# Context keys of one batch projected before the last q chunk, with squares summed on ScalarE, two rotations on VectorE, and a new order at the start of attention

**Trace summary.** The page is one execution under the profiler, slowest core; times in us unless marked ns, Lnnn a source line. Parts: engine busy times, 40 slices in busy tenths (PEclk is TensorE's granted clock), DMA queues, the critical chain, the costliest instruction groups (busy, mean ns, idle before and its releaser), DMA issues. The chain is left out here.

```text
span 870.9 us, 13003 instructions
## 1 busy us (share of the span) xinstructions
PE 841.3 (97%) x4356; PEld 708.3 (81%) x4356; DVE 614.9 (71%) x1241; ACT 477.9 (55%) x904; POOL 355.7 (41%) x423
## 2 busy tenths in 40 slices
PE   7999998899999999999999998999899999999998
PEld 5787786688888888888888887788799989999975
DVE  6559896577767666766767785644368599999955
ACT  4473342466666665666666676421241588888840
POOL 2276767535345253535344231000102365554333
PEclk9999999999999999999999999999999999999999
DMA  8325433611312222221210643653122434222426
GB/s 300 114 94 208 158 134 94 179 47 43 96 43 70 73 57 75 57 79 38 79 43 23 168 128 93 178 145 115 66 104 90 145 123 171 74 74 73 149 88 194
DMA packets 70530, 93.20 MB, mean 107 GB/s; under 512 B 30928, under 2 KB 46016, under 8 KB 68416
## 3 DMA queue, kind: packets, MB, share of 16 engines
q1 hardware_dynamic: 60608, 72.42, 26.5%
q0 software_dynamic: 8848, 18.11, 6.8%
q10 hardware_dynamic: 1008, 1.84, 0.6%
HBM read 102.63 MB, written 27.58 MB: 150 GB/s over the span
## 5 line engine op out<-in xcount | busy, mean ns | idle before, releaser
L892 POOL TENSOR_SCALAR probs<-probs,row_inv 112x487 f32<-112x487 f32 x128 | 86.7, 690 | 162.5 <-DVE row_inv L1023 162.5
L958 ACT ACTIVATE probs<-bank,neg_bias,rq 112x487 f32<-112x487 f32 x128 | 97.0, 758 | 65.5 <-DVE neg_bias L1039 65.3
L1030 DVE CUSTOM_DVE_ANT_0 bank<-bank,mask 112x487 f32<-112x487 f32 x128 | 85.2, 665 | 5.0 <-PE bank L216 4.3
L1013 DVE TENSOR_TENSOR p_t_lo<-bank,p_t_hi 125x448 fp32r<-125x448 f32 x128 | 79.0, 617 | 11.5 <-ACT p_t_hi L935 10.0
L935 ACT ACTIVATE p_t_hi<-bank 125x448 fp32r<-125x448 f32 x128 | 69.2, 541 | 19.8 <-PE bank L1118 19.8
L214 PE MATMUL bank<-wctx_hi,ctx_t_hi 128*125 128x512 f32 x192 | 78.2, 407 | 1.1 <-DVE k_tok L981 0.7
L1118 PEld LDWEIGHTS bank<-ident,probs 112*125 112x125 f32 x512 | 72.0, 188 | 5.3
L215 PE MATMUL bank<-wctx_lo,ctx_t_hi 128*125 128x512 f32 x192 | 76.0, 396 | 0.0
L216 PE MATMUL bank<-wctx_hi,ctx_t_lo 128*125 128x512 f32 x192 | 75.7, 394 | 0.0
L1118 PE MATMUL bank<-ident,probs 112*125 112x112 f32 x512 | 74.4, 271 | 0.0
L1894 DVE TENSOR_TENSOR expert_up_lo<-expert_raw,expert_up_hi 128x1408 fp32r<-128x1408 f32 x42 | 67.9, 1616 | 3.7 <-ACT expert_up_hi L1675 3.7
(11 more groups left out here) (260 smaller groups left out, 2271.2 us busy)
## 6 DMA issues: line engine op xcount, KB each, us to landing
wraw<-in_wqkv SPq DMA_DIRECT2D x7, 1024.0 KB, 5.3
q_roped<-q_out SPq DMA_DIRECT2D x28, 256.0 KB, 2.1
attn_t<-o_t SPq DMA_DIRECT2D x32, 224.0 KB, 3.0
q_tok<-q_roped SPq DMA_DIRECT2D x7, 896.0 KB, 5.7
ctx_raw<-in_ctxt SPq DMA_DIRECT2D x8, 750.0 KB, 4.7
expert_rows<-wo_raw SPq DMA_DIRECT2D x21, 256.0 KB, 2.0
shared_hidden<-attn_t SPq DMA_DIRECT2D x4, 1024.0 KB, 9.1
expert_raw<-attn_t SPq DMA_DIRECT2D x3, 1024.0 KB, 6.2
```

Of the source, the lines that this page charges most:

```text
L892: nc.gpsimd.tensor_scalar(p[:, 0:NKEY], p[:, 0:NKEY], ri[:, col:col + 1], 1.0, ALU.mult, ALU.mult).then_inc(normed, 1)
L958: nc.scalar.activation(Pm[(g % 2) * REP + h][:, 0:NKEY], sbank[h % 2][0:L, 0:NKEY], ACT.Exp, bias=nb[:, col:col + 1], scale=c["rq"][:, bas ...
L1013: nc.vector.tensor_tensor(pT[g % 2][1][:, :, h * L:(h + 1) * L], pbank[h % 2][0:CR, 0:NKT * L].rearrange("r (t l) -> r t l", t=NKT), f32(p ...
L1030: nc.vector.tensor_tensor_reduce(out=scores, in0=scores, in1=mask[:], scale=1.0, scalar=MASKED, op0=ALU.add, op1=ALU.max, accum_out=mx[:, ...
```

**Starting point.**

| | us |
|---|---|
| median of 3 runs | 877.87 |
| lowest and highest of the 3 | 872.83, 878.84 |
| the profiled execution's own time | 872.71 |
| its span in the profile | 870.9 |
| PE busy | 841.3 (97%) |
| DVE, ACT, POOL busy | 614.9, 477.9, 355.7 |

**Computes.**

```python
q = (x @ wq).reshape(B, L, NUM_HEADS, HEAD_DIM)      # 16 heads of 128
k = (x @ wk).reshape(B, L, NUM_KV_HEADS, HEAD_DIM)   # 4 heads of 128
v = (x @ wv).reshape(B, L, NUM_KV_HEADS, HEAD_DIM)
q = rms_norm(q, q_norm_w)
k = rms_norm(k, k_norm_w)
k_ctx = (h_ctx_kv @ wk_ctx).reshape(B, T, NUM_KV_HEADS, HEAD_DIM)
v_ctx = (h_ctx_kv @ wv_ctx).reshape(B, T, NUM_KV_HEADS, HEAD_DIM)
k_ctx = rms_norm(k_ctx, k_norm_w)
q = q * cos + rotate_half(q) * sin
k = k * cos + rotate_half(k) * sin
k_full = jnp.concatenate([k_ctx, k], axis=1)
v_full = jnp.concatenate([v_ctx, v], axis=1)
...
probs = jax.nn.softmax(scores, axis=-1)
out = jnp.einsum('bhlm,bmhd->blhd', probs, v_full)
```

**Modification.**

- In the last q chunk, TensorE projects the three context key tiles of batch 0 before the seven q tiles, and two value tiles behind them (one before). The context is loaded and split one chunk earlier; squares, sums, factors and scaling of these keys stand between the q tiles.
- Squares of q: four ScalarE instructions a tile, each of which also gives its head's sum; the VectorE sum is gone.
- In the last q chunk the last two additions of the rotation are made by VectorE in place of GpSimd. The q factors of that chunk come behind all of them, for tiles 0 to 2 and 3 to 6.
- Weight splits move: that of chunk 3 comes at the end of the k chunk, those of the context weights one after the other in chunks 4 and 5.
- q of the first four heads of batch 0 is loaded within the first stage, and so is the context of batch 1. In attention TensorE begins with the transposes of q and of all keys; the third value tile is projected behind the second head, the value parts are read behind heads 1 to 3, and q of the second group is turned one head later. Projection `("k", 0)` of batch 1 comes behind head 1 in place of head 2.

```diff
...
@@ -61,7 +61,7 @@
-FIRST_BANKS = (5, 6, 7, 4)
+FIRST_PIECES = {("k", 0): 4, ("k", 1): 5, ("k", 2): 6, ("v", 0): 7, ("v", 1): 3}
 W1, W2 = NH // NWO * DM, NH // NWO * DM + NH * 128
...
@@ -275,14 +278,14 @@
         t_done, th, tl = sem("xt_psum"), sem("xt_his"), sem("xt_los")
-        proj, squared, summed, mul_a, mul_b = sem("proj"), sem("squared"), sem("summed"), sem("mul_a"), sem("mul_b")
+        proj, roped_late, summed, mul_a, mul_b = sem("proj"), sem("roped_late"), sem("summed"), sem("mul_a"), sem("mul_b")
         roped, k_ss, k_r, k_fin, v_fin = sem("roped"), sem("k_ss"), sem("k_r"), sem("k_fin"), sem("v_fin")
         cbank, tbank = banks[0:NPB], banks[NPB:NPB + 2]
-        early = [banks[i] for i in FIRST_BANKS]
+        early = {p: banks[i] for p, i in FIRST_PIECES.items()}
@@ -331,14 +334,20 @@
                 def chunk(m, par, k, kind):
+                    if m == NCH - 1:
+                        sp.wait_ge(rows_out[0], before(1, 0, 2) * 16)
+                        sp.dma_start(q_first[1][:], scratch["q"][0, at(0, L), :]).then_inc(tiles["q_first_in"], 16)
                     sp.wait_ge(wlo, m + KT)
                     load(m + 2, par)
-                    if m == 3:
+                    if m == 2:
                         load_ctx(sp, io, tiles, 0)
                         if kind == "q":
-                            sp.wait_ge(roped, (m - 1) * NTT + t + 1)
+                            if m == NCH - 1 and t >= LATE:
+                                sp.wait_ge(roped_late, t - LATE + 1)
+                            else:
+                                sp.wait_ge(roped, (m - 1) * NTT + t + 1)
                             dst, src = scratch["q"][at(m - 2, 1), t * 128:(t + 1) * 128, :], qo[buf]
@@ -351,8 +360,10 @@
                 over_chunks(chunk)(sp)
+                sp.dma_start(tiles["k_tok"][0:L, NCT, :, :], scratch["k"][at(0, L), :].rearrange("l (h d) -> l h d", h=NKV)).then_inc(tiles["kself_in"], 16)
+                sp.wait_ge(tiles["ctx_los"], NCT)
+                load_ctx(sp, io, tiles, 1)
                 store_factors(NQ - 1)
-                sp.dma_start(tiles["k_tok"][0:L, NCT, :, :], scratch["k"][at(0, L), :].rearrange("l (h d) -> l h d", h=NKV)).then_inc(tiles["kself_in"], 16)
...
@@ -381,10 +392,20 @@
+                def context_norm(t):
+                    css, csr, crk = tiles["sums"]
+                    pool.wait_ge(tiles["csummed"], t + 1)
+                    if t:
+                        pool.wait_ge(tiles["cpowered"], t)
+                    pool.sem_inc(waited, 1)
+                    nc.gpsimd.tensor_scalar(csr[:], css[:, t, :], 1.0 / HD, EPS_RMS, ALU.mult, ALU.add).then_inc(tiles["cadded"], 1)
+                    pool.wait_ge(tiles["cadded"], t + 1)
+                    nc.gpsimd.tensor_tensor(crk[:, t, :], csr[:], c["neghalf"][0:CR, 0:NKV], ALU.pow).then_inc(tiles["cpowered"], 1)
+
                 def chunk(m, par, k, kind):
                         return
-                    for t in range(NTT):
+                    for t in range(NTT if m < NCH - 1 else LATE):
                         buf = (par + t) % 2
@@ -399,25 +420,18 @@
                             nc.gpsimd.tensor_tensor(rk[:, t, :], ssk[:, t, :], c["neghalf"][:, 0:4], ALU.pow).then_inc(k_r, 1)
+                        elif m == NCH - 1 and 1 <= t <= NCT:
+                            context_norm(t - 1)
                         elif t == NTT - 1:
-                            factors(m, par, NSPLIT if m == NCH - 1 else 0, NTT)
-                        elif m == NCH - 1 and t == NSPLIT:
-                            factors(m, par, 0, NSPLIT)
+                            factors(m, par, 0, NTT)
+                    if m == NCH - 1:
+                        factors(m, par, 0, SPLIT)
+                        factors(m, par, SPLIT, NTT)
                     if kind == "k":
                 over_chunks(chunk)(pool)
-                for t in range(NCT):
-                    pool.wait_ge(tiles["csummed"], t + 1)
-                    if t:
-                        pool.wait_ge(tiles["cpowered"], t)
-                    pool.sem_inc(waited, 1)
-                    css, csr, crk = tiles["sums"]
-                    nc.gpsimd.tensor_scalar(csr[:], css[:, t, :], 1.0 / HD, EPS_RMS, ALU.mult, ALU.add).then_inc(tiles["cadded"], 1)
-                    pool.wait_ge(tiles["cadded"], t + 1)
-                    nc.gpsimd.tensor_tensor(crk[:, t, :], csr[:], c["neghalf"][0:CR, 0:NKV], ALU.pow).then_inc(tiles["cpowered"], 1)
-
             def weight_dst(m, par, hi):
@@ -461,20 +475,31 @@
                             xt(t + 1)
-                        if t == (2 if m == 0 else 1):
+                        if m not in (2, NCH - 1) and t == (2 if m == 0 else 1):
                             weight(m + 1, 1 - par, k + par)
-                        if m == NCH - 1 and t == 3:
+                        if m == NCH - 2 and t == 3 or m == NCH - 1 and t == 1:
                             weight(m + 2, par, k + 1)
-                        if m == NCH - 2 and t >= NTT - NCT:
+                        if m == NCH - 1 and t < NCT:
+                            act.wait_ge(tiles["kproj"], t + 1)
+                            if t:
+                                act.wait_ge(tiles["csummed"], t)
+                            nc.scalar.activation(tiles["csq"][:], heads(early["k", t][0:CR, :]), ACT.Square).then_inc(tiles["csquared"], 1)
+                        if m == NCH - 3 and t >= NTT - NCT:
                             ctile = t - (NTT - NCT)
                         if kind == "q":
+                            if t == 0:
+                                act.wait_ge(sums_read, max(m - 2, 1))
+                                act.wait_ge(k_squared, 4 * NTT)
                             if not (m == 2 and t < 2):
-                                act.wait_ge(summed, (m - 2) * NTT + t - 1)
-                            nc.scalar.activation(sq[buf][:], src, ACT.Square).then_inc(squared, 1)
+                                act.wait_ge(summed, 4 * ((m - 2) * NTT + t - 1))
+                            for h in range(4):
+                                nc.scalar.activation(sq[buf][:, h, :], src[:, h, :], ACT.Square, accum_out=ss[par][:, t, h:h + 1]).then_inc(summed, 1)
+                            if m == 2 and t < 2:
+                                k_scale(NTT - 2 + t)
                         elif kind == "k":
@@ -487,15 +512,9 @@
                     if kind == "k":
-                        k_scale(NTT - 2)
-                        k_scale(NTT - 1)
+                        weight(m + 2, par, k + 1)
                 over_chunks(chunk)(act)
-                for t in range(NCT):
-                    act.wait_ge(tiles["kproj"], t + 1)
-                    if t:
-                        act.wait_ge(tiles["csummed"], t)
-                    nc.scalar.activation(tiles["csq"][:], heads(early[t][0:CR, :]), ACT.Square).then_inc(tiles["csquared"], 1)
                 act.wait_ge(consts_in, 7 * 16)
@@ -549,20 +568,16 @@
-                def context_keys():
-                    css, csr, crk = tiles["sums"]
-
-                    def scale(t):
-                        dve.wait_ge(tiles["cpowered"], t + 1)
-                        nc.vector.tensor_tensor(tiles["k_tok"][:, t, :, :], heads(early[t][0:CR, :]),
-                                                crk[:, t, :].unsqueeze(2).broadcast_to([CR, NKV, HD]), ALU.mult).then_inc(tiles["kscaled"], 1)
-
-                    for t in range(NCT):
-                        dve.wait_ge(tiles["csquared"], t + 1)
-                        nc.vector.tensor_reduce(css[:, t, :], tiles["csq"][:], AX.X, ALU.add).then_inc(tiles["csummed"], 1)
-                        if t:
-                            scale(t - 1)
-                    scale(NCT - 1)
+                css, csr, crk = tiles["sums"]
+
+                def context_sum(t):
+                    dve.wait_ge(tiles["csquared"], t + 1)
+                    nc.vector.tensor_reduce(css[:, t, :], tiles["csq"][:], AX.X, ALU.add).then_inc(tiles["csummed"], 1)
+
+                def context_scale(t):
+                    dve.wait_ge(tiles["cpowered"], t + 1)
+                    nc.vector.tensor_tensor(tiles["k_tok"][:, t, :, :], heads(early["k", t][0:CR, :]),
+                                            crk[:, t, :].unsqueeze(2).broadcast_to([CR, NKV, HD]), ALU.mult).then_inc(tiles["kscaled"], 1)
@@ -581,11 +596,15 @@
                             dve.wait_ge(tabs, 6)
-                        if t == (2 if m == 0 else 1):
+                        if m not in (2, NCH - 1) and t == (2 if m == 0 else 1):
                             weight(m + 1, 1 - par)
-                        if m == NCH - 1 and t == 3:
+                        if m == NCH - 2 and t == 3 or m == NCH - 1 and t == 1:
                             weight(m + 2, par)
-                        if m == NCH - 2 and t >= NTT - NCT:
+                        if m == NCH - 1 and t < NCT:
```

(128 more changed lines are left out.)

**Estimate beforehand.** TensorE was taken to bound the kernel where the change acts; 5.9 us of waits won less 3.5 us given back made 2.4 us or 0.3%, hence 875.3 us, range 869.5 to 879.5.

**Effect.** Run time went up by 0.91%.

The changed kernel takes 884.65 us (median of 6 runs, 883.12 to 885.24) where the kernel before takes 877.19 us beside it (872.5 to 878.84). The ratio is 1.0091, with a 95% interval of 1.0068 to 1.0113: slower by 7.5 us, where I had forecast 2.4 us less. It lies outside the range that I gave.

What follows compares the result with a forecast made beforehand.

Steps and rivals of the forecast that it cites:

- The seam between k and q chunks: Where the k chunk goes over into q: scaling of two k tiles moves behind the first squares, 1.3 of 1.6 us won.
- The first group of heads: Behind head 1 in attention: two projections in a row make heads 2 and 3 late, 2 us of new TensorE idle time.
- The first key split: Between the last key transpose and the first score: nothing stands there any longer, 1.5 us now idle.
- The end of the first block: TensorE itself should end the block, with keys ahead of the q tiles: 3.1 of 3.5 us won.
- The wait for the first probabilities: In attention: the third value tile now covers this TensorE wait, 1.5 us won.
- Four squares a tile on ScalarE: In the q tiles: four squares of 272 ns stay well below a projection's 2.87 us, so cost nothing.
- three waits in the first 200 us: TensorE's only breaks: 3.5 us at first block end, 1.6 at k to q, 1.5 for first probabilities; all the change can win.
- the strongest rival: First group: GpSimd's batch 1 key factors hold first probabilities, factor and mask loads land late; some 6 us new waits, 880 us.

**Why the prediction was wrong.**

I had forecast 875.3 us, 2.4 us less than before; the kernel became 7.5 us slower. (The median of 877.87 us less 2.4 us is 875.5, so the figure was also 0.2 us low, which decides nothing.) The step that failed is the one that counted as won 1.3 of the 1.6 us that TensorE waited where the k chunk goes over into q, with nothing against them. The main cause of the loss lies there: the first store of q rows now stood in the DMA queue behind 1.75 MB of loads and landed 7.7 us after its issue, and TensorE waited 5.3 us for a bank that hung on it. With these two loads issued behind the fifth q store, and nothing else moved, the wait was gone and the kernel took 877.35 us in place of 884.65; the ratio to the kernel before fell from 1.0091 to 1.0018.

- **The seam between k and q chunks, forecast 1.3 us won.** I had followed the work of the engines and not the list of the queue. The old wait did go: VectorE's split of the next weights (3.01 us) no longer stands between the first two q rotations, and with the two loads moved TensorE had no wait for a rotation at all. But the change lets the last key stores come later, since their scaling stands behind the squares of the first q tiles, and the loads of 1 MB of weights and, new at this place, 0.75 MB of context stand behind these stores. Both then go out at 66.6 and 67.0 us, right ahead of the first q store at 67.5. This store landed at 75.2 us; GpSimd needed its buffer, VectorE needed GpSimd's, and TensorE waited. With only the context load put back 1.8 us came back: the store still landed 5.5 us after its issue, behind the weights. With only the order of scaling and weight split put back 4.7 us came back: the loads went out 3.6 us earlier, the store landed at 70.9 us, and what TensorE still waited (1.7 us) was the old wait for VectorE's weight split. The Trainium skill, page "DMA: Bandwidth & Descriptors", section "Two DMAs through the same engine are not ordered", says that within one queue of a DMA engine descriptors start in order; the trace agrees, as the 256 KB store issued at 67.5 us landed at 75.2 us, just behind the context load ahead of it (74.5 us).
- **The clock, not in the sum at all.** TensorE's granted clock fell from 1.00 to 0.50 during the 5.3 us wait, and nine matmuls then took 3.92 in place of 2.10 us, so this wait cost 1.8 us more than its length. It also fell after the 3.5 us wait in the profile before (0.64 and 0.50 from 148 to 152 us), which I had in hand. In attention the changed kernel ran at half clock twice more, at 162 to 164 us and around 176 us, by estimate 1.6 and 1.7 us. The Trainium skill, page "TensorE: Matmul & The Clock Gate", section "What's actually happening", says that a hardware block sets the clock by how busy the array has been recently; the trace agrees in that each fall stands behind a stop of TensorE.
- **The first group of heads, forecast 2 us of new idle time.** The mechanism was right and the size too small: 4.1 us. Two projections in a row between heads 1 and 2 make heads 2 and 3 late, and the second group's q is split last. With the second projection put back behind head 2 the wait was 2.2 us and the kernel 2.9 us faster than the changed one (1.9 us by the ratios).
- **The first key split, forecast 1.5 us of idle time, measured 2.2.** The last transpose no longer stands alone; ScalarE and VectorE had q and four key tiles to split one after the other.
- **The end of the first block, forecast 3.1 of 3.5 us won, measured 1.3.** TensorE did not end the block, GpSimd did: its power of the last q sums ran from 151.50 to 154.40 us, 1.4 us past TensorE's last matmul, and attention began 2.2 us behind that matmul.
- **The wait for the first probabilities, forecast 1.5 us won:** right, it is gone. **Four squares a tile on ScalarE, forecast to cost nothing:** no trace speaks against it. ScalarE waited for TensorE 42.3 us between them, and with the two loads moved TensorE had no wait in the q chunks with the squares in place; they were not moved back in any run.
- **The list of waits.** I wrote of three waits in the first 200 us. The list of the kernel before has others: 3.3, 1.5 and 0.8 us in the first 25 us, which the change does not aim at, and 0.7 and 0.4 us in attention. None of them changes the sum by much.
- The side on which I had put the strongest rival, 880 us by GpSimd holding the first probabilities and by late loads of factors and mask, was the right one, but its mechanism was not what held. GpSimd had normalised the first probabilities at 172.6 us, before the low part of q was there at 174.13; with the key projection put back it was again the low part of q that came last. The first maximum did wait for the mask, until 161.17 us, 0.6 us behind the first score, while TensorE had work.

From the first score to the sixth exponential the profiles show 5.2 us lost, where 2.0 lost less 1.5 won had been forecast. These 4.7 us alone would have turned the forecast gain of 2.4 us into a loss of about 2.3; the rest of the loss comes from the seam.

The profiles put the loss at the end of the q chunks at 4.8 us, while the loads issued late brought 7.3. The two agree: the last q matmul did start 7.3 us earlier, thus 2.5 us earlier than before, of which 1.6 are the old wait and 0.7 the k chunk's earlier end.

With the order at the seam and the key projection both put back the kernel was level with the one before (876.93 us, ratio 1.0007). Of what I had counted as won, 1.3 us at the block end and 1.5 us for the first probabilities stay there. Against them stand waits of 1.4 us for the key split and 2.2 us for the second group's q, and a clock of 0.50 twice in attention (154 to 158 and 170 to 172 us), where the kernel before has it once (150 to 152 us). What stays open is what each other part of the change costs or gives, as these were not moved back one by one, and why stops of the same length took the clock down in some runs and not in others.

**What to carry to other kernels.**

When work moves on the engines, write down the list of the DMA queue too: a store that frees a buffer should not stand behind a large prefetch. Here the prefetch could go out 8 us later, behind five stores, and no wait of TensorE for it shows. A store that a chain of three engines hangs on delays TensorE once the buffers between them are used up, here two deep between VectorE, GpSimd and the store, and four banks deep between TensorE and VectorE. Count a long stop of TensorE as more than its length: behind the stop of 5.3 us it ran nine matmuls at half clock, which cost 1.8 us more.

**What the runs showed of the hardware.**

A stop of 3.0 us (weights alone ahead of the store) still brought the clock to 0.50 from 76 to 82 us; one of 1.7 us with the seam order put back did not, and it stayed at 1.00 through 82 us. Behind stops of 2.2 us in attention it went both ways. In the changed kernel it was 0.50 from 162 to 164 us after stops of 2.2 us that ended at 155.2 and 159.7 us. With the context load and the key projection both put back, stops of the same length at nearly the same places left it at 1.00 up to 170 us. So the length of a stop did not settle here what the clock did, and two runs can differ by some 1.6 us in this stretch through the clock alone (an estimate: nine matmuls took 3.61 us at half clock, where they take 2.04 at the whole).

With the two loads in flight the DMA engines moved 299 to 328 GB/s in the changed kernel (68 to 74 us). Where the loads went out behind the fifth store they moved 278 and 299 GB/s, and TensorE's matmuls ran at their usual pace beside them: 19 in each 4 us, as many as at 133 GB/s from 74 to 78 us with the seam order put back.
